# A delay loop whose softmax sum and scaling move from VectorE to ScalarE

**Profiler page.** How to read it: one execution, slowest core, us unless ns; L and a number is a source line. 1 busy time by engine, 2 the same in 40 slices (tenths; PEclk the granted TensorE clock), 3 DMA queues, 4 the chain that set the end, 5 groups by cost and what they waited for, 6 DMA issues and landing times.

```text
span 464.6 us, 6760 instructions
## 1 busy us (share of the span) xinstructions
PE 420.0 (90%) x2320; PEld 327.5 (71%) x2320; DVE 268.6 (58%) x800; ACT 138.3 (30%) x278; POOL 130.6 (28%) x170
## 2 busy tenths in 40 slices
PE   5776998988899779899999989999999999899996
PEld 2443654445598667788889878787878888678884
DVE  3699799999786763533553445445454243464442
ACT  3544455442244302422242323122231221111010
POOL 2463754549354315888400000000000000000000
PEclk9999999989999997999999999999999999999999
DMA  5797112201142416363503041200200000000001
GB/s 199 226 362 212 35 51 75 63 0 62 57 134 90 130 38 214 120 210 120 193 28 121 29 151 45 55 27 28 76 1 22 5 24 0 24 1 20 5 23 47
DMA packets 21986, 38.55 MB, mean 83 GB/s; under 512 B 5800, under 2 KB 9640, under 8 KB 21056
## 3 DMA queue, kind: packets, MB, share of 16 engines
q1 hardware_dynamic: 19888, 31.10, 20.8%
q0 software_dynamic: 1776, 6.95, 4.3%
q10 hardware_dynamic: 288, 0.07, 0.1%
HBM read 25.29 MB, written 8.39 MB: 72 GB/s over the span
## 4 chain that ended last, share of the span: by engine, by line
PE 62%; DVE 21%; issue 8%; ACT 4%; DMA 3%; SPq 2%; POOL 1%; DVEq 0%; ACTq 0%
PE bank L1240 58%; PE bank L1250 3%; DVE less L899 1%; DVE mx L1037 1%; DVE cT L854 1%; DVE delay_terms L928 1%; DVE qp L854 1%; DVE less L886 1%; ACT qp L622 1%; DVE expc L902 1%; DMA q_turn<-qp 1%; DVE vsum L905 1%; DVE top L893 1%; DVE wts L911 1%; SPq L440 1%
## 5 line engine op out<-in xcount | busy, mean ns | idle before, releaser
L1037 DVE TENSOR_REDUCE mx<-bank 128x4 f32<-128x512 f32 x64 | 43.7, 689 | 62.4 <-PE bank L1240 62.2
L1240 PEld LDWEIGHTS bank<-vx,ET 128*128 128x128 f32 x512 | 67.3, 192 | 4.4
L802 ACT ACTIVATE ET<-bank 128x512 f32<-128x512 f32 x64 | 38.1, 596 | 106.1 <-PE bank L1240 106.1
L1240 PE MATMUL bank<-vx,ET 128*128 128x119 f32 x512 | 67.0, 272 | 0.0
L498 POOL TENSOR_TENSOR var_eps<-mv,eps 128x1 f32<-128x1 f32 x8 | 1.5, 190 | 196.5 <-DVE mv L850 196.5
L1240 PE MATMUL bank<-never,ident_bf 128*128 128x512 bf16 x128 | 50.6, 395 | 6.8 <-DVE mx L1037 5.9
L1240 PE MATMUL bank<-MA,qp 128*128 128x512 f32 x192 | 49.3, 402 | 1.7 <-DVE X L1128 1.7
L1240 PE MATMUL bank<-MB,WQ 128*128 128x512 f32 x192 | 48.7, 402 | 1.7 <-DVE WQ L854 1.5
L1240 PEld LDWEIGHTS bank<-MB,WQ 128*128 128x128 f32 x192 | 35.0, 188 | 10.2 <-DVE WQ L854 3.0
L1240 PEld LDWEIGHTS bank<-MA,qp 128*128 128x128 f32 x192 | 34.6, 188 | 9.0 <-DVE X L1128 2.5
L1240 PE MATMUL bank<-qst,kst 100*128 100x512 f32 x64 | 38.3, 598 | 0.0
(11 more groups left out here) (147 smaller groups left out, 733.0 us busy)
## 6 DMA issues: line engine op xcount, KB each, us to landing
qst<-q_turn SPq DMA_DIRECT2D x96, 64.0 KB, 2.0
q_turn<-qp SPq DMA_DIRECT2D x4, 1024.0 KB, 4.2
kst<-k_turn SPq DMA_DIRECT2D x96, 32.0 KB, 1.8
ctx_s<-in_ctx SPq DMA_DIRECT2D x8, 256.0 KB, 2.9
X<-in_x SPq DMA_DIRECT2D x8, 256.0 KB, 3.5
spectra<-spectra SPq DMA_DIRECT2D x16, 128.0 KB, 2.4
ctx_s<-in_ctx_turned SPq DMA_DIRECT2D x8, 256.0 KB, 2.7
k_turn<-kp SPq DMA_DIRECT2D x4, 512.0 KB, 2.8
```

What stands on the lines that cost most here:

```text
L802: a.activation(ET[:, s % 4, :, :], bank[:, LESS_RING[s % 2], :], ACT.Exp, scale=DH ** -0.5).then_inc(probs, 1)
L1037: v.reduce_max(mx[:, b % 2, :, r, 2 * half:2 * half + 2].rearrange("p e j -> p j e"), max_bank(b, n).rearrange("p (j e s) -> p j e s", j=2 ...
L1240: return t.matmul(o, l, r, start=start, stop=stop)
```

**Timings so far.**

| | before |
|---|---|
| median of 3 runs | 470.78 us |
| profiled execution, its own time | 466.43 us |
| span of the profiled execution | 464.6 us |
| TensorE matmul (PE) busy | 420.0 us, 90% |
| VectorE (DVE) busy | 268.6 us, 58% |
| ScalarE (ACT) busy | 138.3 us, 30% |
| GpSimd (POOL) busy | 130.6 us, 28% |
| chain that ended last | PE 62%, DVE 21%, issue 8%, ACT 4%, DMA 3% |

**Task.**

```python
qf = jnp.fft.fft(q, axis=2)
kf = jnp.fft.fft(k, axis=2)
corr = jnp.fft.ifft(qf * jnp.conj(kf), axis=2).real
topk = int(C * np.log(L))                     # 9
w, idx = jax.lax.top_k(corr.transpose(0, 1, 3, 2), topk)
w = jax.nn.softmax(w, axis=-1)
for i in range(topk):
    g = jnp.minimum(idx[:, :, None, :, i] + pos, L - 1)
    out = out + w[:, :, None, :, i] * jnp.take_along_axis(v, g, axis=2)
...
x = x + jnp.tanh(g_xattn[0]) * _L0_xattn_ref(_layernorm(x), ctx, ctx)
x = x + jnp.tanh(g_ffn[0]) * _L0_ffn_ref(_layernorm(x), ...)
x = x + jnp.tanh(g_xattn[1]) * _L1_xattn_ref(_layernorm(x), ctx, ctx, ...)
x = x + jnp.tanh(g_ffn[1]) * _L1_ffn_ref(_layernorm(x), ...)
```

**Modification.** ScalarE takes the exponentials of the nine picked values, with the sum as the activation's accumulated output (the seven stand-in values beside the nine are hugely negative); VectorE takes only the reciprocal and keeps the marked exponentials; ScalarE scales them chunk by chunk into `wts`, and TensorE turns each chunk as it comes. Beside this, `correlate(0)` moves ahead of `rows_spectrum(1)` on TensorE, `first_stats(3)` ahead of `pick_eight(0)` on VectorE, and ScalarE's copies of the base weights from row 5 to row 6.

```diff
@@ -148,6 +148,7 @@
         less = sb1("less", [P, 2, C, S + FILL])
         expc = sb1("expc", [P, C, S])
         wts = sb1("wts", [P, C, S])
+        nine = sb1("nine", [P, C, 16])
         wT = sb1("wT", [P, D])
         top16 = sb1("top16", [P, 2, C, 16])
         ntop = sb1("ntop", [P, 2, C])
@@ -217,7 +218,7 @@
         first_prod, corr_prod, corr_mm = sem("first_prod"), sem("corr_prod"), sem("corr_mm")
         picked, neg_top, less8 = (sem(n) for n in ("picked", "neg_top", "less8"))
         exp_kept = sem("exp_kept")
-        exp_c, summed, w_built = (sem(n) for n in ("exp_c", "summed", "w_built"))
+        exp_c, nine_sum, inv_sum, w_scaled = (sem(n) for n in ("exp_c", "nine_sum", "inv_sum", "w_scaled"))
         wt_mm, wt_out, we_mm, wo_mm, inv_mm = (sem(n) for n in ("wt_mm", "wt_out", "we_mm", "wo_mm", "inv_mm"))
         even_prod, odd_prod = sem("even_prod"), sem("odd_prod")
 
@@ -648,10 +649,23 @@
                 act.wait_ge(neg_top, b + 1)
                 act.wait_ge(less8, C * b + C)
                 if b:
-                    act.wait_ge(w_built, b)
+                    act.wait_ge(w_scaled, C * b)
                 for c in range(C):
                     a.activation(expc[:, c, :], bank[:, CORR_BANK[u], c * S:(c + 1) * S], ACT.Exp,
                                  bias=ntop[:, u, c:c + 1]).then_inc(exp_c, 1)
+
+            def weights_scaled(b):
+                u = b % 2
+                act.wait_ge(picked, PICKS * b + 2 * C + 1)
+                for c in range(C):
+                    a.activation(nine[:, c, :], top16[:, u, c, :], ACT.Exp, bias=ntop[:, u, c:c + 1],
+                                 accum_out=vsum[:, u, 0, c:c + 1]).then_inc(nine_sum, 1)
+                act.wait_ge(inv_sum, b + 1)
+                act.wait_ge(exp_kept, b + 1)
+                if b:
+                    act.wait_ge(wt_mm, b)
+                for c in range(C):
+                    a.activation(wts[:, c, :], expc[:, c, :], ACT.Copy, scale=vsum[:, u, 1, c:c + 1]).then_inc(w_scaled, 1)
 
             def weights_turned(b):
                 act.wait_ge(wt_mm, b + 1)
@@ -708,6 +722,8 @@
             context_spectra(2)
             exponentials(0)
             rows_spectrum(2)
+            act.wait_ge(rest_in, 32)
+            weights_scaled(0)
             for b in range(B):
                 weights_turned(b)
                 if b == 3:
@@ -724,12 +740,15 @@
                     rows_spectrum(b + LEAD)
                 if b == 5:
                     attention_high(0)
+                if b == 6:
                     for c in range(C):
                         base_high(c)
-                if b == 6:
                     ahead_high(0, "c")
                     attention_high(1)
                     attention_high(2)
+                if b + 1 < B:
+                    weights_scaled(b + 1)
+                if b == B - 1:
                     turned_high(0, 0)
                     turned_high(1, 1)
                 if b == B - 1:
@@ -898,18 +917,11 @@
                 for c in range(C):
                     v.match_replace(less[:, 1, c, :], top16[:, u, c, 8:16], less[:, 0, c, :], TAKEN).then_inc(picked, 1)
                 dve.wait_ge(picked, PICKS * b + PICKS)
+                dve.wait_ge(nine_sum, C * b + C)
+                v.reciprocal(vsum[:, u, 1, :], vsum[:, u, 0, :]).then_inc(inv_sum, 1)
                 dve.wait_ge(exp_c, C * b + C)
                 v.scalar_tensor_tensor(expc[:], less[:, 1, :, 0:S], TAKEN, expc[:],
                                        ALU.is_equal, ALU.mult).then_inc(exp_kept, 1)
-                dve.wait_ge(exp_kept, b + 1)
-                v.reduce_sum(vsum[:, u, 0, :], expc[:], AX).then_inc(summed, 1)
-                dve.wait_ge(summed, 2 * b + 1)
-                v.reciprocal(vsum[:, u, 1, :], vsum[:, u, 0, :]).then_inc(summed, 1)
-                dve.wait_ge(summed, 2 * b + 2)
-                if b:
-                    dve.wait_ge(wt_mm, b)
-                v.tensor_tensor(wts[:], expc[:],
-                                vsum[:, u, 1, :].unsqueeze(2).broadcast_to([P, C, S]), ALU.mult).then_inc(w_built, 1)
 
             def even_products(b):
                 dve.wait_ge(we_mm, b + 1)
@@ -975,9 +987,9 @@
                 normalise(0, b, b)
             first_stats(2)
             first_products(0)
+            first_stats(3)
             pick_eight(0)
             first_products(1)
-            first_stats(3)
             pick_ninth(0)
             first_stats(4)
             def turned_low(b, u):
@@ -1285,10 +1297,10 @@
                 last.then_inc(corr_mm, 1)
 
             def weights_turned(b):
-                pe.wait_ge(w_built, b + 1)
                 if b + 2 < B:
                     pe.wait_ge(x_spec_out, b + 1)
                 for c in range(C):
+                    pe.wait_ge(w_scaled, C * b + c + 1)
                     last = t.transpose(bank[:, TURN_BANK, c * P:(c + 1) * P], wts[:, c, :], ident)
                 last.then_inc(wt_mm, 1)
 
@@ -1319,6 +1331,8 @@
             context_spectra(0)
             rows_spectrum(0)
             context_spectra(1)
+            pe.wait_ge(rest_in, 32)
+            correlate(0)
             rows_spectrum(1)
             def turned(b, u):
                 pe.wait_ge(normed[1], b + 1)
@@ -1384,8 +1398,6 @@
                                            [WV[:, w, c, :] for w in (0, 1)], c == 0, c == C - 1)
                             last.then_inc(v_mm, 1)
 
-            pe.wait_ge(rest_in, 32)
-            correlate(0)
             context_spectra(2)
             rows_spectrum(2)
             correlate(1)
```

**After the run.** New time over old: 1.0048, so close to no change.

The changed kernel took 468.43 us (median of 20 runs, 464.57 to 473.57) and the kernel before, measured beside it, 465.66 us (20 runs). The ratio is 1.0048 with a 95% interval of 1.0029 to 1.0067: slower by some 2.2 us, clear of noise and inside 2%. A few executions of each kernel take 1.5% or more longer than its fastest; the ratios and intervals leave these out, so a ratio is not exactly the quotient of the two medians. The profiled execution of the changed kernel has a span of 465.8 us, against 464.6 us before.

A forecast was written before the change was run, and what follows sets the result against it. The prediction took the delay loop, roughly 26 to 110 us and paced by VectorE, as the bound; five to six rows at 1.1 us, taken as 7 us off 470.8, gave 463.8 us, range 456.5 to 470.5.

The forecast's parts named there:

- VectorE sets the loop's pace, and about 1.1 us a row are won: Delay loop: VectorE busy 11.13 of 11.5 us a row; two instructions fewer free about 1.45 us, of which 1.1 count.
- The pause of 1.61 us: Delay loop: TensorE stands still 1.61 us per row until VectorE has written `wts`.
- Five to six rows win it, 6 to 7 us: Delay loop: the rows after the first ones, five to six, each win 1.1 us, about 6 to 7 us.
- ScalarE's nine exponentials and scalings do not bound it: ScalarE in the loop: nine instructions take 0.8 to 1.6 us; with some 8 us of work a row it sets no limit.
- The danger named for the other side: ScalarE's in-order queue delays the nine; VectorE waits over a microsecond a row for the sum; the kernel takes 474 us.
- What the loop wins goes straight through to the end: Behind the loop TensorE is busy 24.19 of 26 us, so the loop's gain reaches the kernel's end.
- The first rows win nothing: First rows: no gain; the row around 44 us waited 9.42 us, then for GpSimd's products behind transfers filling the DMA engines.

**Why the prediction was wrong.**

It forecast 463.8 us, 7 us faster than the 470.8 us it set out from; measured against each other the change costs 2.2 us. It went the other way, and for a reason that it did not weigh. The main cause is two moves in ScalarE's queue that came with the new softmax: with both undone the kernel took 460.6 us, 1.5% less than the kernel before, so they cost 2.0% (some 9 us) at the loop's exit. That the measured 468.4 us lies in the stated range of 456.5 to 470.5 us is luck: the range was wide, and started from a median that was 5 us too high.

**"VectorE sets the loop's pace, and about 1.1 us a row are won": right, and undersized.** From the turn of row 3's weights to that of row 6 the kernel before took 35.68 us (62.90 to 98.58) and the changed one 31.86 us (60.67 to 92.53): 1.27 us for each of three rows. (The turn is TensorE's transposing of a row's finished weights; the delayed sum are the matmuls that bring a row's products back to time, its last step in the loop.) TensorE became the limit, as forecast: it works all of the 31.86 us, 10.62 a row. The pause of 1.61 us that the prediction gave to every row is that of row 4; rows 3, 5 and 6 had 1.05, 0.82 and 1.52 us.

**"Five to six rows win it, 6 to 7 us": too much.** From the turn of row 2's weights to that of row 3 it took 11.16 us before and 11.25 us after, so the gain starts with row 3: three rows, 3.8 us. The delayed sum of row 6 then follows its turn after 4.59 instead of 5.52 us, about 0.6 us of this because four matmuls between them took 3.46 us before, with TensorE at a granted clock of 0.66 from 99 to 104 us, and 1.99 us after; the prediction did not count it. Together the loop's stretch is 4.75 us shorter.

**"ScalarE's nine exponentials and scalings do not bound it": right.** The four short exponentials with their sums took 1.27 us in row 6 (89.87 to 91.14 us), inside the 0.8 to 1.6 estimated, and VectorE waited 0.20 us for their sum there. Over the eight rows it waited 1.11, 0.20, 0.21, 0.20, 0.73, 0.21, 0.20 and 0.82 us, against up to half a microsecond estimated. The four scalings took 1.28 us against 1.1 estimated. The danger named for the other side, VectorE waiting over a microsecond in every row for the sum, did not come; only the first row had it. ScalarE worked 7.8 us a row from row 3 to row 6, near the 8 estimated.

**"What the loop wins goes straight through to the end": this step failed.** It was read from a stretch behind the exit (124 to 150 us, TensorE busy 24.19 of 26 us). The exit itself, 93 to 119 us, where the loop hands over to the attention's key and value products and the feed-forward, was not weighed, and the prediction gave no price to two moves in ScalarE's queue that act there. They are the main cause of the outcome. First, ScalarE's four copies of the base weights (2.20 us) moved from row 5, where they had a place between other waits, to row 6 ahead of the copies of the context. GpSimd splits context and key and value weights only after the copies of these, and TensorE's key products wait for the splits (they started 0.10 us after the last split ended); they stand in TensorE's queue ahead of the turn of row 7's weights. Second, ScalarE's copy of the turned inputs moved behind the turned weights of row 7, which wait for all this; VectorE stood 7.34 us for it, with the rest of its queue behind it, the products of row 7 among them. With the base copies put behind those of the context and the key and value weights, the turned inputs' copy back in row 6, and the new softmax kept, the kernel took 460.6 us, a ratio of 0.9847 to the kernel before; with the two moves alone, and the old softmax, it took 472.93 us, a ratio of 1.012. Undoing only the first gave 0.9965, only the second 0.9936. So the rest of the change is worth about 1.5%, most of it the new softmax's (0.9894 with the first rows' order as before, too), and the moves cost 1.2% by themselves and 2.0% on top of the new softmax (1.0048 over 0.9847). Of the 7 us of that 1.5%, the profiles show 4.5 us between row 3 and the end of the loop; where the rest was won is open.

**What made the cost larger than the waits: TensorE's clock.** The key products, the first matmuls of the next stage, ran after TensorE had stood still for 3.08 us. In the changed kernel the granted clock was 0.66 from 103 to 108 us, and the first twelve took 2.70 us; with the base copies later the pause was 0.84 us, the clock 1.00, and they took 1.66 us:

```profile
103.00:108.00 5.00, 4.19 (x23) 4.23 (x24) 0.00 (x0) 0.94 (x4) 5.00 (x5) 0.66 0.02 7
```
```profile
103.00:108.00 5.00, 4.91 (x41) 4.81 (x42) 0.89 (x2) 2.76 (x8) 5.00 (x4) 1.00 0.02 4
```

(the first fence is the changed kernel, the second the one with the base copies later; after the stretch and its length come the busy us of TensorE's matmuls, its weight loads, VectorE, ScalarE and GpSimd, then the granted clock, the DMA engines' share and GB/s). After its second pause, of 2.82 us, the feed-forward took 4.42 us against 2.99 us before. A share of 0.66 over a stretch is a mixture of the two levels, 1.2 and 2.4 GHz; in the kernel with the moves alone 7 us passed at 0.50, the lower one, within 14 us at 0.51, of which TensorE worked 12.69. The Trainium skill, "TensorE: Matmul & The Clock Gate", section "What's actually happening", says that the gate passes half of the pulses when the array has been idle; these rows agree. A pause did not lower the clock each time: before the weights' spectra of row 6 TensorE paused for 1.52 and 0.69 us in the kernel before, and they took 3.46 us; with the moves alone it paused for 1.51 and 0.69 us, and they took 1.98 us. What decided this the runs do not show. The three kernels with one or both of the moves undone were faster than the pauses alone gave reason to expect, by 1 to 3 us, for the clock's sake in part: the slow matmuls behind the pauses had not been counted. The rest of that difference is not explained.

**"The first rows win nothing": borne out from row 2 to row 3, else not settled.** Row 2 to row 3 took as long as before (11.16 and 11.25 us). Row 3 started between 60.67 and 64.55 us in the profiles, with the same scatter among kernels whose first rows are identical. With the first rows' order as before and all else as in the best kernel, the ratio was 0.9894 (0.986 to 0.9928) against 0.9847 (0.9788 to 0.9905).

**The base and the sum.** Five to six rows at 1.1 us are 5.5 to 6.6 us, and the sum took 7. The prediction started from 470.78 us, the median of three runs; more runs of the same kernel gave 465.66 us. Counted from that, the forecast gain of 7 us would have given 458.7 us.

**What to carry to other kernels.**

When a change makes one stage faster, read the rows where that stage hands over to the next, not only those inside it and far behind it: the gain reaches the end only if every queue's head at the handover is free earlier as well. In a diff, take each line that only changes an engine's order as a change of its own, and ask which in-order queues now stand behind it; here two such moves, made together with the new softmax, cost 9 us (2.0%) and the rest of the change won 7 (1.5%). Price a new pause of TensorE with the slow matmuls that can follow it, and not with the pause alone. Before reading a lead from two single profiles, count from a common landmark: here the start of row 3 alone scattered by 2.9 us between kernels with the same first rows.

**What the runs showed of the hardware.**

A pause of 3.08 us before the key products went with a granted clock of 0.66 behind it, and one of 0.84 us with 1.00; twelve feed-forward products took 2.99 to 3.02 us after pauses of 0.63 and 0.94 us, and 4.42 and 4.58 us after pauses of 2.82 and 2.97 us. Twelve key products took 1.66 to 1.68 us after pauses of 0.36 to 0.84 us, and 2.42, 2.70 and 2.90 us after 2.65, 3.08 and 3.20 us. After the longest of these, in the kernel before with only the two moves made, the granted clock was 0.51 from 110 to 124 us, though TensorE worked 12.69 of the 14 us; after 3.08 us, in the changed kernel, it was 1.00 again from 108 to 112 us.

An exponential of 128x16 with its sum is two instructions on ScalarE (timeline of the changed kernel):

```profile
90.17 0.29 ACT L661 ACTIVATE nine<-top,ntop 128x16 f32<-128x16 f32 x1
90.37 0.19 ACT L661 ACTIVATION_READ_ACCUMULATOR nine<-top,ntop 128x1 f32 x1
```

The four come every 0.29 us, so reading the accumulator costs little beside the next exponential, and 16 elements cost nearly as much as 128 do (a scaling of 128x128 comes every 0.3 us).

VectorE's keeping of the exponentials, two inputs in SBUF, took 0.66 us in row 6 of the changed kernel and 1.44 us in row 7, where GpSimd was splitting WK and WV (in the kernel before it was 0.69 and 1.61 us):

```profile
101.14 1.44 DVE L923 SCALAR_TENSOR_TENSOR expc<-less,expc 128x512 f32<-128x512 f32 x1
```

The Trainium skill, "SBUF — State Buffer", section "SBUF: two separate sides", has it that such an instruction of VectorE and one of GpSimd take turns at a shared pair of ports, the later one waiting. The row agrees; the split of WV beside it took 1.71 us, where it took 1.27 us before the change. No run here took GpSimd's work away to test it.
